# Attention's chunk sums as trees of additions on VectorE, and the softmax part of the output kept in PSUM

## The diff under test

Each sum of eight chunks, one `tensor_reduce` over a rearranged view, becomes three `tensor_tensor` additions: four chunks onto four, two onto two, one onto one, with a semaphore between them. The softmax part of the output is written back to the PSUM region `o_pw` that it was read from, not to the SBUF tile `t1`, and the last addition reads it there; TensorE now waits for that addition before it writes `o_pw` for the next unit.

```diff
+        s4, halves = k.sb(c, "s7_chunk_halves", [P, 2, 4, L]), k.sem("s7_halves")
-        t1 = k.sb(c, "s7_softmax_part", [P, L])
...
-                    pe.wait_ge(parts, 3 * u + 2)
+                    pe.wait_ge(parts, 3 * u + 3)
...
-            def chunk_sums(n, cols):
-
-                return nc.vector.tensor_reduce(zs[:, n, cols], pw[:, n, 0:NKC - 1, cols].rearrange("p j l -> p l j"),
-                                               AX.X, ALU.add)
+            def chunk_sums(v, n, half):
+
+                cols = slice(half * L, half * L + L)
+                base, x = 4 * v + 2 * half, s4[:, half]
+                nc.vector.tensor_tensor(x, pw[:, n, 0:4, cols], pw[:, n, 4:8, cols], ALU.add).then_inc(halves, 1)
+                dve.wait_ge(halves, base + 1)
+                nc.vector.tensor_tensor(x[:, 0:2], x[:, 0:2], x[:, 2:4], ALU.add).then_inc(halves, 1)
+                dve.wait_ge(halves, base + 2)
+                return nc.vector.tensor_tensor(zs[:, n, cols], x[:, 0], x[:, 1], ALU.add)
...
-                    chunk_sums(m, slice(0, L)).then_inc(exp_summed, 1)
+                    chunk_sums(v, m, 0).then_inc(exp_summed, 1)
...
-                    chunk_sums(m, slice(L, 2 * L)).then_inc(cauchy_summed, 1)
+                    chunk_sums(v, m, 1).then_inc(cauchy_summed, 1)
...
-                    nc.vector.scalar_tensor_tensor(t1[:], o_pw[:, 0:L], 0.5, rz[:, 0:L], ALU.mult, ALU.mult).then_inc(parts, 1)
+                    nc.vector.scalar_tensor_tensor(o_pw[:, 0:L], o_pw[:, 0:L], 0.5, rz[:, 0:L], ALU.mult,
+                                                   ALU.mult).then_inc(parts, 1)
...
-                    nc.vector.tensor_tensor(fT[:, n, ds(L * b, L)], t1[:], t2[:], ALU.add).then_inc(parts, 1)
+                    nc.vector.tensor_tensor(fT[:, n, ds(L * b, L)], o_pw[:, 0:L], t2[:], ALU.add).then_inc(parts, 1)
```

## The computation

```python
S = jnp.einsum('bhnd,bhmd->bhnm', Q, K) / dh ** 0.5
W_tau = jax.nn.softmax(S, axis=-1)
W_sigma = 1.0 / ((1.0 + jnp.abs(S) / b_) ** 2 + t_ ** 2)
W_sigma = W_sigma / W_sigma.sum(axis=-1, keepdims=True)
tau = jnp.einsum('bhnm,bhmd->bhnd', W_tau, V)
sigma = jnp.einsum('bhnm,bhmd->bhnd', W_sigma, V)
f = 0.5 * tau + 0.5 * sigma
```

## The kernel as it stood

| what | value |
|---|---|
| time, median of 3 runs | 1280.52 us (1279.68 to 1280.96) |
| profiled execution's own time | 1280.01 us |
| its span in the profile | 1278.2 us |
| TensorE matmul busy (PE) | 992.0 us, 78% of the span |
| VectorE busy (DVE) | 805.0 us, 63% |
| ScalarE busy (ACT) | 558.3 us, 44% |
| GpSimd busy (POOL) | 519.1 us, 41% |
| from 520 to 660 us, inside the attention | TensorE 130.31, VectorE 129.12, ScalarE 82.40, GpSimd 75.68 of 140 us |

### One profiled run, no edit

One profiled execution on the slowest core, in us unless ns is written; L12 is line 12 of the kernel. 1 busy time (PEld: TensorE's weight loads), 2 busy tenths in 40 slices (PEclk: granted clock), 3 DMA queues, 4 the chain that ended last, 5 costly groups with the idle time before them and its releaser, 6 DMA issues. The chain is left out here.

```text
span 1278.2 us, 18021 instructions
## 1 busy us (share of the span) xinstructions
PE 992.0 (78%) x5374; PEld 776.6 (61%) x5374; DVE 805.0 (63%) x1651; ACT 558.3 (44%) x862; POOL 519.1 (41%) x416
## 2 busy tenths in 40 slices
PE   6959958981675967999999999740524999999996
PEld 2537745661343645766666766530424999999996
DVE  1656865646896326999999999586873344444431
ACT  1338962214675324655655655200103444555441
POOL 6020005421000114555555554254462666666663
PEclk9959978996997987999999999975556999999998
DMA  9316000000000126242433422001235244445422
GB/s 326 123 21 191 0 1 0 1 0 0 1 0 0 38 61 91 38 74 46 64 63 48 74 42 33 1 0 67 92 125 126 48 104 107 103 107 112 89 24 24
DMA packets 58059, 78.84 MB, mean 62 GB/s; under 512 B 9080, under 2 KB 50529, under 8 KB 55585
## 3 DMA queue, kind: packets, MB, share of 16 engines
q1 hardware_dynamic: 48482, 65.28, 21.3%
q0 software_dynamic: 9536, 13.07, 5.9%
HBM read 56.18 MB, written 22.14 MB: 61 GB/s over the span
## 5 line engine op out<-in xcount | busy, mean ns | idle before, releaser
L1254 PE MATMUL ps<-s_exp_and_cauchy,s_value_blocks 128*128 128x282 f32 x576 | 158.4, 412 | 2.6 <-issue 2.6
L1360 DVE TENSOR_REDUCE s_chunk_sums<-s_exp_and_cauchy 128x141 f32<-128x1128 f32 x64 | 152.4, 2383 | 0.0
L1222 POOL TENSOR_TENSOR s_value_blocks<-s_values,s_head_sum 128x1024 f32<-128x1024 f32 x32 | 75.5, 2360 | 156.8 <-PE ps L1286 151.2
L1893 ACT ACTIVATE s_hidden<-ps 128x360 f32<-128x360 f32 x128 | 60.5, 473 | 138.5 <-PE ps L1754 136.4
L1254 PEld LDWEIGHTS ps<-s_exp_and_cauchy,s_value_blocks 128*128 128x128 f32 x576 | 102.2, 190 | 24.6 <-issue 3.2
L1791 POOL TENSOR_TENSOR s_hidden_low<-s_hidden,s_hidden_high 128x360 fp32r<-128x360 f32 x64 | 83.0, 1300 | 80.1 <-ACT s_hidden_high L1894 79.9
L1754 PE MATMUL ps<-s_w_high,s_hidden_low 128*120 128x256 f32 x384 | 107.8, 281 | 0.0
L1754 PE MATMUL ps<-s_w_low,s_hidden_high 128*120 128x256 f32 x384 | 107.6, 280 | 0.0
L1754 PE MATMUL ps<-s_w_high,s_hidden_high 128*120 128x256 f32 x384 | 107.5, 280 | 0.0
L1754 PE MATMUL ps<-s_xT_high,expert_w_high 128*128 128x360 f32 x256 | 90.5, 353 | 11.4 <-ACT s_hidden_high L1894 10.1
L1242 PE MATMUL ps<-qT,s_key_blocks 128*128 (+1 forms) x576 | 83.0, 301 | 9.8 <-POOL s_key_blocks L1213 9.8
(11 more groups left out here) (289 smaller groups left out, 2380.3 us busy)
## 6 DMA issues: line engine op xcount, KB each, us to landing
s_values<-values SPq DMA_DIRECT2D x128, 128.0 KB, 3.7
expert_w<-in_w_dram SPq DMA_DIRECT2D x16, 1024.0 KB, 7.6
expert_rows<-empty_rows SPq DMA_DIRECT2D x8, 731.2 KB, 10.3
s_rows<-expert_rows SPq DMA_DIRECT2D x8, 731.2 KB
patches<-in_patches_dram SPq DMA_DIRECT2D x2, 1536.0 KB, 12.9
values<-s_v SPq DMA_DIRECT2D x6, 384.0 KB, 2.5
out_dram<-H SPq DMA_DIRECT2D x6, 384.0 KB, 2.9
s_values<-values SPq DMA_DIRECT2D x128, 16.0 KB, 3.8
```

The source lines that it names most:

```text
L1222: nc.gpsimd.tensor_tensor(vb[:, n, 0:NKC - 1, :], v8[:, slot, 0:NKC - 1, cols], same_head, ALU.mult).then_inc(vb_ready, 1)
L1254: nc.tensor.matmul(o_pw, vb[:, n, j, :], pw[:, n, j, :], start=(j == 0), stop=(j == NKC - 1), skip_group_check=True)
L1360: return nc.vector.tensor_reduce(zs[:, n, cols], pw[:, n, 0:NKC - 1, cols].rearrange("p j l -> p l j"), AX.X, ALU.add)
L1893: nc.scalar.activation(hid[:, r % RING, :], ps[:, 2 + r % 2, 0:HC], ACT.Silu)
```

## Expected

A ring through TensorE and VectorE (scores, maxima, first chunk sum, negated maximum, head sums, shift, next scores) bounds a step. Saving 0.5 us over 32 steps, 16 us, plus 1 us for filling and draining: 1280.5 - 17 is 1263.5 us, range 1258 to 1271.

## Timing with the edit

Run time went down by 1.5%.

| kernel | time, median | ratio to the kernel before, 95% interval |
|---|---|---|
| before | 1280.62 us (1279.68 to 1280.96) | |
| with the change | 1260.79 us (1259.41 to 1261.94) | 0.9846 (0.9829 to 0.9863) |

What follows compares the result with a forecast made beforehand.

Steps and rivals of the forecast that it cites:

- the price of a tree: First chunk sum on VectorE: three additions at 1.50 us plus two waits make 1.8 us, against the reduction's 2.30 us.
- the cap on what it can give back: TensorE's idle time before the head sums: a shorter first sum can give back at most 0.66 us a step.
- lie in slack: Attention loop: the second tree and the output's addition lie in slack; only the first tree saves, about 0.5 us a step.
- two waits of VectorE on itself: Between a tree's three additions: about 0.15 us each, as before the output's addition.
- the two rows: Profiled additions: 768 elements in 958 ns, 141 at best in 305; about 1.04 ns an element and 158 ns fixed.
- filling and draining: At the attention loop's start and end: they add about 1 us to the 16 us saved over 32 steps.
- this wait is met in time: Later waits on the output's addition are met in time, since it should come sooner; no size given.
- The way to slower: Both trees stretched beside GpSimd, the first to about 4 us: near 1330 us; slower by over 0.2% had chance 0.06.

## Afterwards

### Why the prediction was right

The kernel was forecast at 1263.5 us, with a range of 1258 to 1271, and took 1260.79 us: direction, cause and range were right, and two steps of the working were off, the price of a tree and the cap on what it can give back.

**The main cause.** The first chunk sum stood between the head maxima and the negated maximum only because VectorE works in program order, and TensorE waited for that negated maximum in each of the 30 steps that have head sums to do beside a newest unit. As a tree the sum holds it back by 1.47 us, not 2.30 us, and the step fell by the same 0.83 us, from 10.01 to 9.18 us; the loop fell from 314.6 to 289.6 us, by 25.0 us, and the waits of TensorE's weight loads ahead of the head sums fell by 25.2 us. Two kernels show that it is this sum's place and not VectorE's load: with only the first sum as a tree the kernel took 1258.5 us, ratio 0.9816 (0.9800 to 0.9832), and with only the second, which saves VectorE as much, 1281.2 us, ratio 0.9998 (0.9989 to 1.0008).

**The second tree and the write back to PSUM lie in slack.** The prediction said so of the second tree and of the output's addition, which the write back shortens, and both were shown. With the second sum alone as a tree VectorE waited 1.01 us for the inverse sums, and nothing was gained. With the write back alone the output's addition fell from 743 to 305 ns and the time rose by 1.4 us, ratio 1.0016 (1.0007 to 1.0026); with both trees and no write back the time was 1256.3 us.

**The price of a tree was too high.** It was put at 1.8 us, of which 0.3 us were two waits of VectorE on itself, sized by the 0.16 us before the output's addition. Before a dependent addition of a tree the engine idled only 0.03 us, and the negated maximum, which does not need the sum, starts 0.09 us before the last addition is over. The additions themselves cost what the two rows gave: 739, 457 and 306 ns against 745, 452 and 305. Beside the 2.30 us of the reduction the saving was so 0.83 us a step, where 0.5 was forecast.

**The cap was too low.** The idle time of 0.66 us ahead of TensorE's head sums was taken for all that a shorter sum can give back, but the step gave back 0.83; over the loop such waits of the products came to 21.2 us, and the loop gave back 25.0. The 0.66 is that of the matrix products' rows, whose ends are modelled; the weight load for the same head sums waited 1.10 us, and 0.27 us after the change, which is again 0.83 less. The Trainium skill has a like warning on the page Perfetto Trace Analysis, under Identifying the Most-Contended Engine: the busy share of matrix products is no good measure of how close TensorE is to its limit, and the busy share of weight loads is one of the two that it names instead. The trace agrees: after the change TensorE's products are busy for 99.96 of 100 us from 600 to 700 us, and weight loads for 74.86, with a wait left in each step.

**Where the rest went.** The loop gave 25.0 us and the span of the first profile only 18.1. The prediction expected 1 us from filling and draining; instead 2.1 us were lost ahead of the loop, 4.0 at its end and 0.8 behind it. At the end TensorE waited 0.33 us longer before each of the last two groups of value products, since it now waits for the output's addition; the prediction had held that this wait is met in time, which is true inside the loop alone. The other 3.4 us came from a granted clock of 0.50 (1.2 GHz) during those two groups. A second profile of the same kernel, with the same idle times, had 1.00 (2.4 GHz) there, and in that second series of runs the kernel took 1258.2 us, 23.0 us less than the kernel before. The stretch ahead of the loop took 488.2 us there, as before the change. So the slow products and the 2.1 us ahead of the loop belong to one execution. That the forecast of 17 us came near the measured 19.8 is in part luck, since two errors worked against each other: the saving of a step was put too low, and losses outside the steady loop were left out.

**The way to slower did not come about.** The prediction's case for a slower kernel was that GpSimd stretches the additions of both trees, to about 4 us for the first one. But in the steady loop the first tree runs while GpSimd is idle, and the second ended at 650.39, 0.11 us after GpSimd had started at 650.28. Of the 64 first additions of a tree only two took over 0.75 us, at the loop's two ends: 1.48 us at 497.94 and 0.91 us at 781.36, both beside GpSimd.

### What to carry to other kernels

In an engine that runs in program order, look for the instruction that another engine waits for and ask what stands ahead of it without being needed: here only that work was worth shortening, and the same saving one instruction later was worth nothing. The plainer remedy, to issue the negated maximum ahead of the first sum, was not run, so what it gives is not shown; the weight loads still wait 9.2 us in all at this place. Take TensorE's idle time from the weight loads as well as from the products, since the latter's ends are modelled. Cut both traces into stretches before explaining a total: here the stretch that was changed gained 25.0 us, and in one profile untouched ones gave 3 us of it back.

### What the runs showed of the hardware

A reduction over a rearranged view, whose eight numbers for one result lie 282 words apart, cost 2383 ns for 1128 elements, 2.1 ns each. The additions, which read the same numbers in rows of 141, took 739 ns for 564 results and 306 for 141, about 1.02 ns for each further result on top of some 0.16 us (an estimate from these two); so three instructions over 987 results beat one over 1128 elements. It is not the price of every reduction: the one for the maxima, over a rearranged view too but read from PSUM, took 1482 ns for 1269 elements, 1.17 ns each. The Trainium skill, in Vector Engine (DVE) Microarchitecture Reference, under Measured stream behaviour on trn2, states that the full rate needs adjacent pairs of words and that a port that hops at each element is slower, though it also has a one-source stream with such hops at the full rate. No run here changed the stride alone; the rates fit the rule and do not show it.

An addition of VectorE with both operands in SBUF that meets GpSimd ends shortly after GpSimd's instruction. Before the change the output's addition began at 653.26, GpSimd's multiplication ended at 653.81 (651.45 + 2.36), and the addition ended at 653.98. With one operand in PSUM it took 303 to 308 ns in all 32 cases, also where GpSimd was at work (the one at 652.06 lies inside GpSimd's 2.36 us from 650.28). At the loop's end of the changed kernel a tree's first addition met GpSimd's last multiplications:

```profile
779.32 2.35 POOL L1222 TENSOR_TENSOR s_value_blocks<-s_values,s_head_sum 128x1024 f32<-128x1024 f32 x1 [6.33 <-PE ps L1286]
...
781.36 0.91 DVE L1362 TENSOR_TENSOR s_chunk_halves<-s_exp_and_cauchy 128x564 f32<-128x564 f32 x1 [0.27 <-ACT s_exp_and_cauchy L1343]
781.63 0.95 POOL L1224 TENSOR_TENSOR s_value_blocks<-s_values,s_head_sum 128x128 f32<-128x128 f32 x1
```

GpSimd's multiplication ended at 781.67 and the addition at 782.27, 0.19 us longer than its usual 0.72; the next multiplication of GpSimd, started meanwhile, took 0.95 us, against 0.45 in an undisturbed step. The Trainium skill says on the page SBUF — State Buffer, under SBUF: two separate sides, that VectorE with two SBUF inputs and GpSimd share a pair of ports as an exclusive lock for a whole instruction. The traces agree in that whoever comes second is late, though by a little less than the rest of the other's instruction: the output's addition by 0.42 us where GpSimd had 0.55 us left, the tree's by 0.19 of 0.31, GpSimd by 0.50 of 0.64.

TensorE's granted clock fell to 0.50 (1.2 GHz) in the last two groups of value products in one of two profiles of one program, after idle times that were equal to 0.01 us.
